# Two stacked attention layers on 8 cores: split ends of wide fp32 products, a new order in the opening, and new groups and row placement in layer 1

## What was changed

The last of the k-products of each wide fp32 product in `project_qk`, `values`, `project1`, `fold1` and `widen` is issued as two matmuls, of 448 and of 64 columns. In the opening, `project_u` goes ahead of the row tiles of its block for the first six of eight blocks. In layer 1 the groups of pairs become mostly threes; rows are shared out over the pairs with weight 4 for a pair that ends a group and 2 for another, and at a group's end two of the rows are issued between the first round of `sums1` and the second. VectorE's `double` moves ahead of the last such maxima. Some stages move by one pair, and six letters of the table that says which engine splits a tile change.

```diff
@@ -52,11 +52,15 @@
 SKEW = 20
 WRING = 10
 SRING = 6
+SHARE = (2, 4)
+MID = 2
+U_LATE = 2
+TAIL = 64
 XT_FIRST = 6
 
 EARLY = ((8, 0, 5, 3, 15, 29),
          (8, 5, 6, 7, 6, 15),
-         (8, 6, 7, 7, 20, 22),
+         (8, 6, 7, 7, 21, 22),
          (9, 0, 4, 7, 23, 31))
 
 WROWS = ((0, 9), (9, 25), (26, 41))
@@ -78,12 +82,13 @@
 
 def groups_of(i):
 
-    cuts = {0: [0, 5, 6, 10, SECOND, NW], NOWN - 1: [0, 4, 8, 12, 14, NW]}.get(i, [0, 4, 8, 11, NW])
+    cuts = {0: [0, 3, 6, 10, SECOND, NW], NOWN - 1: [0, 3, 6, 9, 11, 14, NW]}.get(i, [0, 3, 6, 9, 12, NW])
     return [list(range(i * NW + a, i * NW + b)) for a, b in zip(cuts, cuts[1:])]
 
 
 WGROUPS = [group for i in range(NOWN) for group in groups_of(i)]
 ENDS = {group[-1]: g for g, group in enumerate(WGROUPS)}
+GROUPS = {group[-1]: group for group in WGROUPS}
 GROUP_OF = {w: g for g, group in enumerate(WGROUPS) for w in group}
 BLOCK_SUMMED = [ENDS[(i + 1) * NW - 1] + 1 for i in range(NOWN)]
 FIRST_SUMMED = ENDS[SECOND - 1] + 1
@@ -180,6 +185,16 @@
         plan("tensor", SLOT[after, js[3]], "turn_h", unit)
         plan("act", SLOT[after, js[3]] + 1, "h_take", unit)
 
+def row_slots(start, end):
+    return [w for w in range(start, end) for _ in range(SHARE[w in ENDS])]
+
+
+def early_rows(w):
+
+    n = len(WROWS_AT[w])
+    return max(n - MID, 0) if w in ENDS and len(GROUPS[w]) > 1 else n
+
+
 for unit, first, last, block, start, end in EARLY:
     end = spread(by_chunk(unit, ARRIVAL[first:last]), list(range(SLOT[block, start], SLOT[block, end])), ROWS_AT)
     if unit == LAYER1 and last == NBLK - 1:
@@ -187,13 +202,13 @@
 early = [row for at in ROWS_AT for row in at]
 left = {unit: [row for row in by_chunk(unit, ARRIVAL) if row not in early] for unit in range(LAYER1 + 1, LAYER1 + NOWN)}
 for i, (start, end) in enumerate(WROWS):
-    plan_maximum(LAYER1 + 1 + i, spread(left[LAYER1 + 1 + i], list(range(start, end)), WROWS_AT), "w")
+    plan_maximum(LAYER1 + 1 + i, spread(left[LAYER1 + 1 + i], row_slots(start, end), WROWS_AT), "w")
 
 for engine, w, stage in (("wdve", 0, "take_sums"), ("wtensor", 0, "fold1"), ("wact", 0, "g_hi"),
                          ("wact", 0, "h_keep"), ("wdve", 1, "g_lo"), ("wtensor", 2, "turn_h"), ("wact", 4, "h_take")):
     plan(engine, w, stage, NBLK - 1)
 
-spread(by_chunk(LAYER1, ARRIVAL[-1:]), [4, 4], WROWS_AT)
+spread(by_chunk(LAYER1, ARRIVAL[-1:]), [3, 2], WROWS_AT)
 for engine, w, stage in (("wdve", 4, "maximum"), ("wtensor", 7, "turn_max"), ("wact", 6, "decay"),
                          ("wact", SECOND - AHEAD - 1, "put_max"), ("wtensor", 14, "spread_decay")):
     plan(engine, w, stage, AGAIN)
@@ -206,7 +221,7 @@
         plan("wact", w, "take_sums1", unit)
     for stage, after in (("turn_l", 0), ("spread_l", 2), ("widen0", 4), ("widen1", 9)):
         plan("wtensor", w + after, stage, unit)
-    for stage, after in (("invert_l", 1), ("normalise", 3), ("finish0", 4), ("finish1", 9)):
+    for stage, after in (("invert_l", 1), ("normalise", 3), ("finish0", 5), ("finish1", 9)):
         plan("wdve", w + after, stage, unit)
 
 
@@ -229,8 +244,8 @@
 
 WAYS = {"a": ("act", "pool"), "b": ("act", "dve"), "c": ("dve", "pool"), "d": ("dve", "dve"), "w": ("whole", "whole")}
 SPLITS = ("daacbccccccccccccccccadaccccccccccccccacaccaccabccbdbdccbcacccac"
-          "ccdbacacccccacccacccaccaacbbacccacaccccccccccbaaccacacccacaccccc"
-          "ccccacacacccacccacccccacacccacccacccccccacccacacccacbccdccacccad"
+          "ccdbacacccccacccacccaccaacabbcccacaccccccccccbaaccacaccccdaccccc"
+          "cccbacacacccacccacccbcacacccacccacccccccacccacacccacbccdccacccad"
           "cccaawaaaaaaaadacaadbccaaacdbabbaadacacabacaaaabaacdcaacaaaaaaaa")
 HI, LO = zip(*(WAYS[way] for way in SPLITS))
 
@@ -487,8 +502,8 @@
                 if i >= 2:
                     eng.wait_ge(qk_lo, 2 * (i - 1))
                 for k in range(CT):
-                    mm = eng.matmul(st[0:rows, i % 2, :], w_all_sb[:, k, cols], x_of(n)[:, k, :],
-                                    start=(k == 0), stop=(k == CT - 1))
+                    mm = product(st[0:rows, i % 2, :], w_all_sb[:, k, cols], x_of(n)[:, k, :],
+                                 start=(k == 0), stop=(k == CT - 1))
                 mm.then_inc(qk_psum, 1)
 
             def project_u(i, s):
@@ -506,6 +521,13 @@
                                     stop=(i % 2 == 1 and s == SUB - 1 and k == CT - 1), skip_group_check=True)
                 if i % 2 == 1 and s == SUB - 1:
                     mm.then_inc(u_psum, 1)
+
+            def product(to, weights, moving, start, stop):
+
+                if not stop:
+                    return eng.matmul(to, weights, moving, start=start, stop=False, skip_group_check=True)
+                eng.matmul(to[:, :-TAIL], weights, moving[:, :-TAIL], start=start, stop=True, skip_group_check=True)
+                return eng.matmul(to[:, -TAIL:], weights, moving[:, -TAIL:], start=start, stop=True, skip_group_check=True)
 
             def row_tile(k):
                 unit, s, c = ROWS[k]
@@ -593,25 +615,26 @@
                     take_aux(x1_ok, CT * unit + c + 1)
                 eng.wait_ge(y_ok, CT * (unit + 1))
                 for k in range(CT):
-                    mm = eng.matmul(values_bank(unit, c), w_v_sb[:, k, c * P:(c + 1) * P], y[:, k, :],
-                                    start=(k == 0), stop=(k == CT - 1))
+                    mm = product(values_bank(unit, c), w_v_sb[:, k, c * P:(c + 1) * P], y[:, k, :],
+                                 start=(k == 0), stop=(k == CT - 1))
                 mm.then_inc(v_psum, 1)
 
             def project1(unit):
                 take_aux(h_rows_ok, stacked(unit), fg_ok, fg_steps(stacked(unit)))
                 eng.wait_ge(x1_ok, CT * (unit + 1))
                 for k in range(CT):
-                    mm = eng.matmul(aux[0:3 * D, 0, :], w_fgh_sb[:, k, :], x_own[:, k, at(unit)],
-                                    start=(k == 0), stop=(k == CT - 1))
+                    mm = product(aux[0:3 * D, 0, :], w_fgh_sb[:, k, :], x_own[:, k, at(unit)],
+                                 start=(k == 0), stop=(k == CT - 1))
                 mm.then_inc(fgh_psum, 1)
 
             def fold1(unit):
                 take_aux(h_rows_ok, stacked(unit), fg_ok, fg_steps(stacked(unit)))
                 eng.wait_ge(gsum_ok, 2 * (unit - NOWN + 1) - (unit == NBLK - 1))
                 if unit == NBLK - 1:
-                    eng.matmul(aux[0:3 * D, 0, :], fold[0:2 * D, :], gh0[:, at(unit - NOWN)], start=True, stop=False)
-                eng.matmul(aux[0:3 * D, 0, :], fold[:, :], y[:, 0, :], start=(unit < NBLK - 1), stop=True)\
-                   .then_inc(fgh_psum, 1)
+                    eng.matmul(aux[0:3 * D, 0, :], fold[0:2 * D, :], gh0[:, at(unit - NOWN)], start=True, stop=False,
+                               skip_group_check=True)
+                product(aux[0:3 * D, 0, :], fold[:, :], y[:, 0, :], start=(unit < NBLK - 1), stop=True)\
+                    .then_inc(fgh_psum, 1)
 
             def turn_h(unit):
                 bank = h_bank(unit)
@@ -642,7 +665,7 @@
                                     start=True, stop=True)
                 mm.then_inc(st1_psum, 1)
 
-            def sums1(w):
+            def sums1(w, rows):
 
                 g = ENDS[w]
                 group, i = WGROUPS[g], w // NW
@@ -670,6 +693,9 @@
                         eng.wait_ge(signal, value)
                         mm = eng.matmul(acc[XROWS:P, 0, :], ones[:, :], total, start=(opens and n == 0),
                                         stop=(closes and n // 3 == len(sums) - 1))
+                    if n == 0:
+                        for row in rows:
+                            row_tile(row)
                 mm.then_inc(pv1_done, 1)
 
             def spread_decay(unit):
@@ -703,7 +729,7 @@
                     take_aux(o_ok, CT * (unit - LAYER1) + c + 1)
                     to = aux[:, 0, :]
                 eng.wait_ge(x0_ok, unit - LAYER1 + 1)
-                eng.matmul(to, w_o_sb[:, c * P:(c + 1) * P], x0n[:, :], start=True, stop=True).then_inc(o_psum, 1)
+                product(to, w_o_sb[:, c * P:(c + 1) * P], x0n[:, :], start=True, stop=True).then_inc(o_psum, 1)
 
             stages = {"turn_max": turn_max, "turn_factor": turn_factor, "project1": project1, "fold1": fold1,
                       "turn_h": turn_h, "turn_l": turn_l, "spread_decay": spread_decay, "spread_l": spread_l,
@@ -735,10 +761,12 @@
                     eng.wait_ge(k_copied, sum(n >= NOWN for n in ARRIVAL[:i + 1]))
                 if i + 2 < NBLK:
                     project_qk(i + 2)
+                for s in range(SUB if i < NBLK - U_LATE else 0):
+                    project_u(i, s)
                 for s in range(SUB):
                     row_tile(k)
                     k += 1
-                for s in range(SUB):
+                for s in range(SUB if i >= NBLK - U_LATE else 0):
                     project_u(i, s)
             eng.wait_ge(ident_ok, 2)
```

(13 more changed lines are left out.)

## The computation

```python
def layer0(x, q_weight, k_weight, v_weight, gamma):     # x: (4, 256, 64, 64), n = 4096, D = 32
    q = einsum('dc,bcn->bdn', q_weight, xf)
    k = einsum('dc,bcn->bdn', k_weight, xf)
    v = einsum('oc,bcn->bon', v_weight, xf)
    attn = softmax(einsum('bdi,bdj->bij', q, k), axis=-1)
    return gamma[0] * einsum('bcj,bij->bci', v, attn) + x

def layer1(x, wf, bf, wg, bg, wh, bh, wv, bv, gamma):
    f, g, h = (einsum('bcn,oc->bon', xf, w) + b for w, b in ((wf, bf), (wg, bg), (wh, bh)))
    attn = softmax(einsum('bcq,bck->bqk', f, g), axis=-1)
    x0 = einsum('bck,bqk->bcq', h, attn)                 # 32 channels
    v = einsum('bcn,oc->bon', x0, wv) + bv
    return v * gamma[0] + x

out = layer1(layer0(x))
```

## Baseline

| | us |
|---|---|
| median of 3 runs | 631.92 (631.38 to 632.72) |
| the profiled execution's own time | 631.32 |
| its span, slowest core (fastest core) | 629.5 (626.7) |
| TensorE (PE) busy | 593.9 (94%), 2562 instructions |
| VectorE (DVE) busy | 447.4 (71%) |
| ScalarE (ACT) busy | 477.8 (76%) |
| GpSimd (POOL) busy | 417.0 (66%) |
| granted clock, 480 to 510 us and 510 to 540 us | 0.83 and 0.94 (1.00 from 60 to 480 us) |
| chain that ended last | PE 76%, DVE 11%, ACT 7%, issue 4%, DMA 1% |

### One profiled run, no edit

The page is one execution under the profiler, slowest core; times in us unless marked ns, Lnnn a source line. Parts: engine busy times, 40 slices in busy tenths (PEclk is TensorE's granted clock), DMA queues, the critical chain, the costliest instruction groups (busy, mean ns, idle before and its releaser), DMA issues.

```text
span 629.5 us, 7885 instructions; the slowest of 8 cores (626.7 to 629.5 us)
## 1 busy us (share of the span) xinstructions
PE 593.9 (94%) x2562; PEld 397.4 (63%) x2562; DVE 447.4 (71%) x760; ACT 477.8 (76%) x1040; POOL 417.0 (66%) x343
## 2 busy tenths in 40 slices
PE   8998889999989999998999999999989999999896
PEld 3775667677758777775777776677746444444332
DVE  2898787988777778677778777378468657767341
ACT  3997889998889999789989878967768354544660
POOL 3277876983748777776878856775849175545692
PEclk9997999999999999999999999999999698999997
DMA  8900000000000000000000000000000000000001
GB/s 230 333 29 1 0 2 0 2 1 1 0 2 0 2 1 1 1 2 0 1 1 1 1 1 0 1 1 1 0 1 1 1 1 2 17 18 18 17 29 39
DMA packets 5032, 11.87 MB, mean 19 GB/s; under 512 B 800, under 2 KB 1152, under 8 KB 4480
## 3 DMA queue, kind: packets, MB, share of 16 engines
q1 hardware_dynamic: 4992, 11.37, 5.6%
HBM read 9.28 MB, written 2.10 MB: 18 GB/s over the span
## 4 chain that ended last, share of the span: by engine, by line
PE 76%; DVE 11%; ACT 7%; issue 4%; DMA 1%; SPq 0%; ACTq 0%
PE mx L524 13%; PE acc_own L572 8%; PE st L552 8%; PE acc_own L573 8%; PE acc_own L574 8%; PE acc L665 7%; DVE negmax L968 7%; PE acc L587 4%; PE acc L588 4%; ACT mx L802 3%; PE st L641 2%; PE st L490 2%; PE acc_own L504 2%; PE acc_own L641 2%; ACT e_t L836 2%
## 5 line engine op out<-in xcount | busy, mean ns | idle before, releaser
L460 POOL TENSOR_TENSOR p_lo<-e_t,p_hi 128x512 fp32r<-128x512 f32 x227 | 290.4, 1297 | 120.8 <-DVE p_hi L1001 76.8
L968 DVE TENSOR_REDUCE negmax<-mx 128x1 f32<-128x512 f32 x368 | 247.6, 687 | 118.2 <-PE mx L524 116.6
L802 ACT ACTIVATE mx<-mx,negmax 128x512 f32<-128x512 f32 x240 | 160.1, 667 | 36.4 <-DVE negmax L968 34.0
L836 ACT ACTIVATE e_t<-st 128x512 f32<-128x512 f32 x256 | 153.8, 602 | 22.3 <-PE st L552 21.1
L524 PE MATMUL mx<-k_stack,q_stack 96*128 96x512 f32 x368 | 152.4, 432 | 15.1 <-ACT mx L802 11.2
L469 POOL TENSOR_TENSOR s<-e 128x512 f32<-128x512 f32 x64 | 81.8, 1309 | 53.0 <-PE acc L671 52.7
L1001 DVE TENSOR_REDUCE p_hi<-e_t 128x512 fp32r<-128x512 f32 x159 | 107.4, 676 | 5.3 <-ACT e_t L836 5.3
L524 PEld LDWEIGHTS mx<-k_stack,q_stack 96*128 96x128 f32 x368 | 70.8, 192 | 62.8 <-ACT mx L802 29.5
L572 PE MATMUL acc_own<-p_hi,xt_hi 128*128 128x512 f32 x256 | 107.3, 419 | 1.0 <-DVE y L1024 1.0
L552 PE MATMUL st<-q_stack,k_stack 98*128 98x512 f32 x256 | 104.1, 408 | 4.1 <-ACT e_t L836 2.9
L573 PE MATMUL acc_own<-p_hi,xt_lo 128*128 128x512 f32 x256 | 101.5, 396 | 0.0
(11 more groups left out here) (136 smaller groups left out, 638.0 us busy)
## 6 DMA issues: line engine op xcount, KB each, us to landing
xt_raw<-in_xt SPq DMA_DIRECT2D x4, 1024.0 KB, 19.0
x_own<-in_x SPq DMA_DIRECT2D x4, 512.0 KB, 9.7
x_oth<-in_x SPq DMA_DIRECT2D x4, 512.0 KB, 9.9
out<-y SPq DMA_DIRECT2D x8, 256.0 KB, 2.4
w_vn_sb<-in_w_vn SPq DMA_DIRECT2D x1, 256.0 KB, 6.1
w_v_sb<-in_w_v SPq DMA_DIRECT2D x1, 256.0 KB, 16.5
w_all_sb<-in_w_all SPq DMA_DIRECT2D x1, 160.0 KB, 2.4
w_fgh_sb<-in_w_fgh SPq DMA_DIRECT2D x1, 96.0 KB, 9.1
```

The costliest lines, as they stand in the source:

```text
L460: eng.tensor_tensor(p_lo[:, t % RING, :], e_t[:, t % RING, :], p_hi[:, t % RING, :].bitcast(F32), ALU.subtract).then_inc(lo_ok["pool"], 1)
L802: eng.activation(row_bank(k), row_bank(k), ACT.Exp, bias=negmax[:, kind, s, c:c + 1], accum_out=lpart[:, kind, s, c:c + 1]).then_inc(rowsu ...
L836: eng.activation(e_t[:, t % RING, :], st[:, t % 2, :], ACT.Exp).then_inc(exp_ok, 1)
L968: eng.tensor_reduce(negmax[:, maxima_of(unit), s, c:c + 1], row_bank(k), AX.X, ALU.max, negate=True)\
```

## Forecast, written ahead of the run

The prediction took TensorE, busy for 94% of the span, to bound the kernel. Its terms summed to -3.4 - 4.5 + 2.8 + 2.0 = -3.1 us, from 631.9 to 628.8 us, range 623.5 to 633.0.

## On the chip

Change in run time: +0.69%.

| | us |
|---|---|
| before, median of 12 runs | 631.40 (629.81 to 634.69) |
| changed, median of 12 runs | 636.25 (632.80 to 638.15) |
| ratio | 1.0069, 95% interval 1.0053 to 1.0084: slower |
| the profiled execution's own time | 637.73 |
| its span, slowest core (fastest core) | 635.9 (627.0) |

The forecast was 628.8 us in a range of 623.5 to 633.0. The time lies outside it, on the slower side. In some executions further down, the cores of one die ran at a lower clock and the time was longer by up to 61 us; these stand in the medians, but not in the ratios and not in the counts and medians of cores.

A forecast was written before the change was run, and what follows sets the result against it.

The forecast's parts named there:

- The step that failed: Opening: TensorE dense either way; rows come 1.7 us later at its start, regained before the last two blocks; counted nothing.
- some microseconds of noise in layer 1: Layer 1: granted clock, 0.83 in one stretch, may move either way by some microseconds; only widens the range.
- four rounds less: Layer 1: the new groups take 46 rounds instead of 50, worth 3.4 us less.
- row tiles better placed: Layer 1: better placing of rows returns 4.5 us of at most 7.1 us spent at VectorE's pace.
- seams: Layer 1: leaving rounds costs 0.2 us each; three more groups and about 11 split groups give 2.8 us back.
- the three terms: Layer 1: fewer rounds -3.4 us, better placed rows -4.5 us, cost of leaving rounds +2.8 us.
- The short ends: 32 wide products: two short instructions each, 0.13 us a product, 4 us at most; about half vanishes in waits, 2.0 us.
- The strongest counter-case: Inside the rounds: VectorE, held up by bunched rows, delays doubled sums; saved waits return, 636.8 us; slower overall given 0.21.

## Looking back

### Why the prediction was wrong

**The main cause.** In the opening the change puts the u products ahead of a block's row tiles for six of eight blocks, and behind them for the last two. At the seam between the two orders, the row tiles of two blocks stand back to back (39 to 44 us). The second four wait for banks that ScalarE still reads, and TensorE, dense there before (busy 5.00 of 5 us from 40 to 45 us), waits 0.76 to 0.79 us and is then spaced out. On some cores the granted clock then falls to 0.50 at about 44 us and stays there for 20 us, instead of 7 to 10 us at about 50 us; a set of 16 u products takes 3.51 us there instead of 1.89. In the profile two of eight cores were hit; the first sum of their layer 0 began at 61.0 and 61.5 us, that of the other six at 55.0 to 57.8. The time is that of the slowest of eight cores, so a rare event on a core is a usual one in the time: 9 of 12 runs had a core above 633.5 us, where the kernel before had none in 37 runs. With the old order put back, the kernel took 631.84 us instead of 636.25; the new order alone, in the kernel before, took 639.08 instead of 632.29; and four products with unused results that fill the wait brought the time to 633.47. The number of cores whose clock fell before 49 us also goes with the wait: none of eight with the wait filled or the old order, two with 0.76 to 0.79 us, and with 1.07 to 1.13 us five in one kernel and three in another. Why one core falls and the next doesn't, no run shows.

The Trainium skill, "TensorE: Matmul & The Clock Gate", section "HAM oscillation — how this bites in real kernels", describes this kind of loss for waits on DMA of several microseconds between bursts of matmuls. The runs agree with it in kind (half clock after a wait, full clock with the wait filled), but not in size: here a wait of 0.79 us was enough. The Trainium skill, "TensorE: Matmul & The Clock Gate", section "What's actually happening", says that the gate's rhythm is not tied to the kernel's start, so that the point of change moves from run to run. The trace is in line with it, though it doesn't show it: all eight cores had the same wait of 0.76 to 0.79 us, and two fell.

**The step that failed.** The forecast said that in the opening TensorE is dense either way and that rows coming 1.7 us later are made up for, and it counted nothing. What it put at nothing cost 4.4 us (636.25 us, 631.84 with the old order back). Dense holds for the steady part of the opening (4.4 us a block, true of both orders), but not for the block where the order turns over. There two loads of ScalarE come together: on core 4 it copies the last projected block until 40.9 us, and only then takes up the waiting row sums, at 0.67 us per row tile where TensorE issues one per 0.46 us. Nor are the late rows made up for on the cores that keep their clock: their first sum starts at 56.5 us on average, with the old order back at 55.3. The clock did appear in the forecast, but only as some microseconds of noise in layer 1, not as something that the change could trigger in the opening.

**The gain of layer 1 was about right, and was spent.** Forecast were -3.4 us for four rounds less, -4.5 us for row tiles better placed, and +2.8 us for seams, -5.1 us in all. With the opening's old order, whole products and the row tiles of the next paragraph spread out again, the kernel took 628.03 us, 4.3 us less than the kernel before, and the stretch from the last sum of layer 0 to the end 139.2 us instead of 143.0. So the three terms together came to about -4 us; how that divides among them was not tried. Without that spreading the stretch was 137.8 us, but part of those 5.2 us is only that on some cores a half-clock stretch came ahead of it. In the changed kernel VectorE's maxima fell from 16.1% to 7.7% of the last stretch of the chain of waits. Rounds fell from 50 to 46 as counted.

**A term that was missing.** The change also gathers four row tiles of layer 1 at one score tile near the end of layer 0; the forecast passed over it. Two banks take two of them, and the third waits 0.55 us for VectorE; TensorE also waits 0.39 us for GpSimd just ahead, where two of the tiles had stood. With the old order of the opening and whole products, layer 0 was 1.3 us longer for it on cores that kept their clock (431.7 against 430.4 us), and 3.4 to 4.5 us on the five of eight whose clock fell behind it. The time was 631.93 us, as the kernel before; with the rows spread over two score tiles again, 628.03 us, 4.3 us faster than the kernel before beside it. So this one place held back what layer 1 had gained.

**A term that was about right, and can't be seen in the time.** The short ends (a wide product's last piece issued as 448 and 64 columns) were priced at 0.13 us a product, and 2.0 us in the time. In the opening a block took 4.54 us instead of 4.44, so 0.10 us, and layer 0 with its 15 such products took 433.1 us on cores that kept their clock instead of 431.7 with whole ones, 0.09 us each. The median of all cores was 628.4 us with short ends and 626.5 without, both with the old order, so 1.9 us. The times don't show it: 631.84 and 631.93 us, since more cores of the latter's profile lost the clock at 471 to 474 us (five against two). Whether that is chance is not settled; short ends alone, without the gathered rows, were not tried.

**The strongest counter-case** named the wrong mechanism. It had VectorE delaying the doubled sums inside the rounds, at 636.8 us. The number is near the measured 636.25 by luck: from the last sum of layer 0 to the end the changed kernel was shorter, 140.2 us instead of 143.0, not longer.

### What to carry to other kernels

When the order of two kinds of work is changed for a part of a loop only, look at the iteration where the orders meet: the same work stands there twice in a row, and whoever empties its banks is the limit for that moment. A wait under a microsecond on TensorE can cost many times its length where it brings the clock down (here 0.79 us, and the hit cores started layer 0 some 5 us behind the others), and where the time is that of the slowest of eight cores, one late core in nine is enough to set the median. Compare the spans and clocks of all cores before and after, not only the slowest one's page, and take one stage at a time: here a gain of 4.3 us was hidden by two places with less than a microsecond of waiting each.

### What the runs showed of the hardware

- The same program in the same execution fell on two cores and not on the other six, with the same wait. The spans of the cores in that execution ranged over 8.9 us.
- Four products with unused results, 0.9 us of work in place of the wait, kept the clock up until 51 us on all eight cores of the profile.
- A fp32 product of 512 columns that ends in a piece of 64 takes about 0.1 us more than in one piece.
